# Two Gelu mixture-of-experts stages: from every expert for every token to routed tiles of 128 rows

## The diff under test

Both Gelu stages become a dispatch. Per batch element, each of 1,024 tokens has two rows (its first and its second expert), sorted by expert into 23 tiles of 128 rows (2*8 + 8 - 1). A tile is transposed, multiplied in float32 with one expert's up weights, put through Gelu once, multiplied with its down weights, and stored. Each token gathers two rows and adds them with its two weights. The dense form, its weight splitting and its routing are removed. The float32 weights are loaded once and stay in SBUF for both stages.

Where the pieces stand: in `a`, both elements are normed and routed before the first tile. In `c`, element 0 is normed and routed as tasks in attention's last unit, and its rows are scattered there; element 1 is routed beside element 0's tiles. Element 0's gather runs beside element 1's tiles. Element 1's gather, add, norm and projection run in attention's first unit (after `a`), or between the two elements' tiles of Relu stage `d` (after `c`), whose tiles now run as two separate runs of 15.

```diff
+TOP = 2
+NTG = TOP * HT + E - 1
+GKEEP = (16, 16)
 def gelu_tasks(st, nxt):
     if st is gelus[0]:
+        before = [k for b in range(B) for k in rows_of(st, b) + [t(w, b) for w in GROUTED]]
+    else:
+        before = []
+        vector.update({0: [t("stats", 2)], 2: [t("norm", 2), t("stats", 3)], 4: [t("norm", 3)], 7: [t("gpick", 1)],
+                       10: [t("gslots", 1)]})
+        tensor.update({3: [t("turn", 2)], 5: [t("turn", 3)], 6: [t("glogits", 1)], 9: [t("gcount", 1)]})
+    vector.update({40: [t("gadd", 0), (nxt, "stats", 0)], 43: [(nxt, "norm", 0), (nxt, "stats", 1)], 45: [(nxt, "norm", 1)]})
 def relu_tasks(st, nxt):
+    if st is relus[0]:
+        before = [t(w, 0) for w in ROUTED]
+        between = [(gelus[1], "gadd", 1)] + rows_of(st, 1) + [t(w, 1) for w in ROUTED]
+        runs = ((0, NTL), (NTL, B * NTL))
 def gelu_mixture_tensor(e, st, nxt):
-    for i in range(NGS + 1):
...
-                products(ps[:, fc, :], lambda a: wup[:, a, k, fc * P:(fc + 1) * P],
-                         lambda b: xp[:, b, bass.ts(tb, TB)], True, True).then_inc(MX["up_done"], 1)
...
+    for s in range(B * NTG + 2):
+        n = st["ghalf"] * NTG + s
+        if s < B * NTG:
...
+            e.transpose(ps[:, 2 + n % 2, 0:P], gxt[b][:, i, :], ident[:]).then_inc(GT["t1_done"], 1)
+        if 1 <= s <= B * NTG:
+            n1 = n - 1
+            b1, i1 = divmod(s - 1, NTG)
+            of[s - 1] = e.value_load(gexpert_of[0:1, b1, i1:i1 + 1], min_val=0, max_val=E - 1)
+            e.wait_ge(GT["xT_ready"], n1 + 1)
+            e.wait_ge(GT["weight_copied"], n1 + 1)
+            at_least(e, GT["act_done"], n1 - 1)
+            for c in range(nf):
+                mm = e.matmul(ps[:, n1 % 2, c * P:(c + 1) * P],
+                              gwup[:, n1 % 2, c * P:(c + 1) * P],
+                              gxT[:, n1 % 2, :], start=True, stop=True)
+            mm.then_inc(GT["up_done"], 1)
+        if s >= 2:
+            n2, ex = n - 2, of[s - 2]
+            e.wait_ge(GT["act_done"], n2 + 1)
+            at_least(e, GT["y_copied"], n2 - 1)
+            for c in range(nf):
+                mm = e.matmul(ps[:, 4 + n2 % 2, 0:P], ghT[:, n2 % 2, c * P:(c + 1) * P],
+                              wdn[:, bass.ds(ex, 1), c, :].rearrange("p e d -> p (e d)"), start=(c == 0), stop=(c == nf - 1))
+            mm.then_inc(GT["y_done"], 1)
+        for task in along.get(s, []):
+            task_tensor(e, *task)
 def gelu_mixture_scalar(e, st, nxt):
+        if s < B * NTG:
...
+            e.copy(gxT[:, n % 2, :], ps[:, 2 + n % 2, 0:P]).then_inc(GT["xT_ready"], 1)
+        if 1 <= s <= B * NTG:
...
+            e.activation(ghT[:, n1 % 2, :], ps[:, n1 % 2, :], ACT.Gelu).then_inc(GT["act_done"], 1)
+        if s >= 2:
...
+            e.copy(gxt[b][:, i, :], ps[:, 4 + n2 % 2, 0:P]).then_inc(GT["y_copied"], 1)
 def gelu_mixture_vector(e, st, nxt):
+            ex = e.value_load(gexpert_of[0:1, b, i:i + 1], min_val=0, max_val=E - 1)
+            at_least(e, GT["up_done"], n - 1)
+            e.tensor_copy(gwup[:, n % 2, :], wup[:, bass.ds(ex, 1), :].rearrange("p e f -> p (e f)")
+                          ).then_inc(GT["weight_copied"], 1)
 def gelu_scatter(m, b):
+    for k in range(TOP):
+        for i in range(HT):
+            e.indirect_dma_start(scratch[f"xs{b}"], bass.IndirectOffsetOnAxis(ap=gslot_of[:, b, k, i:i + 1], axis=0),
+                                 xn[:, b * HT + i, :], None).then_inc(grows_moved[b], 16)
 def top_vector(st, what, g):          # "gadd"
+    e.wait_ge(grows_moved[g], GMOVE * (2 * m + 2))
+    for k in range(TOP):
+        for i in range(HT):
+            xs = x[:, g * HT + i, :]
+            e.scalar_tensor_tensor(out=xs, in0=gyg[g][:, k, i, :], scalar=gweight[:, g, k, i:i + 1], in1=xs,
+                                   op0=ALU.mult, op1=ALU.add).then_inc(GT["added"], 1)
```

More of the change, by code:

```diff
@@ L332, in opening_tasks, with rows_of @@
             return [(st, w, g) for g in blocks for w in tasks_of(st)]
[L334 to L342, removed]
+        def rows_of(st, b):
+            return [(st, w, g) for g in range(b * NTB // B, (b + 1) * NTB // B) for w in tasks_of(st)]
@@ L356, in gelu_tasks @@
-            early = [(what, g) for _, what, g in early_tasks if st is after[0]] if after else []
+            weights = [t("gweights", b) for b in range(B)]
             if st is gelus[0]:
[L358 to L362, removed]
@@ L405, in relu_tasks @@
             along[B * NTL + 2] = [t("add", n) for n in range(HT)]
             if nxt:
-                along[B * NTL + 2] += [(nxt, w, g) for g in range(NTB // B) for w in tasks_of(nxt)]
-            return before, along
+                along[B * NTL + 2] += rows_of(nxt, 0)
+            return before, between, runs, along
         AT = {k: sem(f"att_{k}") for k in (
@@ L493, in opening @@
         def opening():
-            yield from [("s", 0, n) for n in range(NSB)]
+            second = {6: (0, 1), 10: (2,), 11: (3, 4), 15: (5,), 16: (6,), 20: (7,)}
+            for n in range(NSB):
+                yield ("s", 0, n)
+                yield from [("second", 0, k) for k in second.get(n, ())]
             yield from [("returned", 0, n) for n in range(NRE)]
+        second_tasks = [(gelus[0], "gadd", 1)] + rows_of(stage_of["attention"], 1) + [(stage_of["attention"], "qkv", 1)]
+        assert len(second_tasks) == 8
         closing = [("pv", -1, NST - 1), ("ocopy", -1, 1), ("oturn", -1, 1)]
@@ L533, in _ @@
-            sp.dma_start(earlier[:], t_in["earlier"].partition_broadcast(P)).then_inc(consts_in, 16)
-            gelu_weights(gelus[0], range(1, 2))
-            sp.dma_start(x[:, TPB:NT, :], x_dram[:, TPB:NT, :]).then_inc(x_in, 16)
-            sp.dma_start(xn[:, TPB + HT, :], t_in["before"]).then_inc(x_in, 16)
-            gelu_weights(gelus[0], range(2, SLOTS))
+            sp.dma_start(x[:, TPB:HT, :], x_dram[:, TPB:HT, :]).then_inc(x1_in, 16)
+            sp.dma_start(rb[0][:], t_in["rb0"].partition_broadcast(P)).then_inc(route_in, 16)
@@ new lines, in _, with gelu_fetch @@
+            sp.wait_ge(pool_step, 1)
+            clear(0)
+            for ex in range(0, E, 2):
+                sp.dma_start(wup[:, ex:ex + 2], t_in["up0"][:, ex:ex + 2]).then_inc(weights_in, 16)
+                sp.dma_start(wdn[:, ex:ex + 2], t_in["dn0"][:, ex:ex + 2]).then_inc(weights_in, 16)
+            def gelu_fetch(m, b):
+                sp.wait_ge(grows_moved[b], GMOVE * (2 * m + 1))
+                if m == 1 and b == 0:
+                    sp.wait_ge(AT["max_done"], NSB * NU)
+                    sp.wait_ge(AT["st_done"], 2 * NST * (NU - 1))
+                if m == 1 and b == 1:
+                    sp.wait_ge(AT["proj_added"], NTB)
+                for g, (i0, i1) in enumerate(GLOADS):
+                    sp.dma_start(gxt[b][:, i0:i1, :], scratch[f"xs{b}"][i0 * P:i1 * P, :].rearrange("(i p) d -> p i d", p=P)
+                                 ).then_inc(xt_in[b][g], 16)
@@ L837, in relu_mixture_tensor @@
             nf = F1 // P
-            before, along = relu_tasks(st, nxt)
+            before, between, runs, along = relu_tasks(st, nxt)
             for task in before:
@@ new lines, in relu_mixture_tensor @@
+            for first, last in runs:
+                if first > 0:
+                    for task in between:
+                        task_tensor(e, *task)
+                for s in range(first, last + 3):
+                    n = st["half"] * NTL + s
+                    if s < last:
+                        b, i = divmod(s, NTL)
+                        if i == 0:
+                            at_least(e, RT["xT_ready"], n)
+                            if b == 0:
+                                keep(KEEP[0])
+                                e.wait_ge(rows_moved[b], MOVE * (2 * m + 1))
+                            keep(KEEP[1 + b])
+                            e.wait_ge(RT["slots_ready"], st["half"] + b + 1)
+                        g = [i0 <= i < i1 for i0, i1 in LOADS].index(True)
+                        if i == LOADS[g][0]:
+                            e.wait_ge(xt_in[b][g], 16 * (len(gelus) + m + 1))
+                        at_least(e, RT["xT_ready"], n)
+                        e.transpose(ps[:, 5, 0:P], xt[:, b, i, :], ident[:]).then_inc(RT["t1_done"], 1)
+                    if first + 1 <= s <= last:
+                        n1 = n - 1
+                        b1, i1 = divmod(s - 1, NTL)
+                        of[s - 1] = e.value_load(expert_of[0:1, b1, i1:i1 + 1], min_val=0, max_val=E - 1)
+                        e.wait_ge(RT["xT_ready"], n1 + 1)
+                        at_least(e, RT["h_copied"], n1 - 1)
+                        e.matmul(ps[:, n1 % 2, 0:F1], xsT[:, n1 % 2, :], up1[:, bass.ds(of[s - 1], 1), :].rearrange("p e f -> p (e f)"),
+                                 start=True, stop=True).then_inc(RT["up_done"], 1)
+                    if first + 2 <= s <= last + 1:
+                        n2 = n - 2
```

(70 more changed lines are left out.)

886 lines of the change are left out of this document (331 added, 555 removed).

## The computation

```python
logits = x_flat @ router_w + router_b
probs = jax.nn.softmax(logits, axis=-1)
top_w, top_idx = jax.lax.top_k(probs, TOP_K)            # TOP_K = 2
comb = jnp.sum(top_w[..., None] * jax.nn.one_hot(top_idx, E, dtype=x.dtype), axis=1)
for e in range(E):
    h = jax.nn.gelu(x_flat @ expert_up[e].T, approximate=False)
    output = output + comb[:, e:e + 1] * (h @ expert_down[e].T)
...
x = x + 0.5 * _L0_ffn_ref(_layernorm(x), ...)           # stages a and c
x = x + 0.5 * _L1_ffn_ref(_layernorm(x), ...)           # stages d and f: one expert per token
```

## The kernel as it stood

| | |
|---|---|
| time, median of 3 runs | 1359.68 us (1359.09 to 1371.06) |
| the profiled execution's own time (its span) | 1389.3 us |
| TensorE matmul busy | 1105.4 us (80%) |
| VectorE, ScalarE, GpSimd busy | 939.3, 775.9, 754.5 us |
| matmuls of the Gelu stages (both, line 782) | 196.3 + 196.1 us |
| granted TensorE clock, 100 to 200 us (stage `a`) | 1.00 |
| granted TensorE clock, 340 to 600 us (attention) | 0.86 |

### One profiled run, no edit

One profiled execution on the slowest core, in us unless ns is written; L12 is line 12 of the kernel. 1 busy time (PEld: TensorE's weight loads), 2 busy tenths in 40 slices (PEclk: granted clock), 3 DMA queues, 4 the chain that ended last, 5 costly groups with the idle time before them and its releaser, 6 DMA issues. The chain is left out here.

```text
span 1389.3 us, 26829 instructions
## 1 busy us (share of the span) xinstructions
PE 1105.4 (80%) x9728; PEld 712.6 (51%) x9728; DVE 939.3 (68%) x2104; ACT 775.9 (56%) x1511; POOL 754.5 (54%) x659
## 2 busy tenths in 40 slices
PE   5899998588888888688999969553688888884783
PEld 4677775122222222266788746322566666654562
DVE  7867867777777776478777723456578888885332
ACT  6868864136565666677877714236555665541231
POOL 4876686643332321188667661623378888781322
PEclk9999999559898979899999989775779999875896
DMA  8200000301211110011000012103311111101122
GB/s 238 67 17 1 1 1 0 61 6 26 31 31 31 32 31 0 1 61 61 1 1 1 0 60 67 51 6 119 81 38 39 41 39 40 32 14 67 58 78 65
DMA packets 92154, 55.39 MB, mean 40 GB/s; under 512 B 54253, under 2 KB 85749, under 8 KB 91128
## 3 DMA queue, kind: packets, MB, share of 16 engines
q1 hardware_dynamic: 89975, 49.48, 13.4%
q0 software_dynamic: 2048, 4.20, 1.0%
HBM read 31.06 MB, written 14.20 MB: 33 GB/s over the span
## 5 line engine op out<-in xcount | busy, mean ns | idle before, releaser
L1606 POOL TENSOR_TENSOR arena<-arena 128x512 f32<-128x512 f32 x126 | 214.7, 1724 | 87.0 <-ACT arena L1326 35.8
L1643 POOL TENSOR_TENSOR hr<-arena,hr 128x512 fp32r<-128x512 f32 x128 | 183.2, 1439 | 63.3 <-ACT hr L1226 61.8
L782 PE MATMUL ps<-xp,wup 128*128 128x512 f32 x768 | 196.3, 406 | 15.2 <-POOL wup L1617 8.5
L1326 ACT ACTIVATE arena<-ps 128x512 f32<-128x512 f32 x256 | 142.9, 597 | 108.1 <-PE ps L1029 103.7
L782 PE MATMUL ps<-hr,wdn 128*128 128x512 f32 x768 | 196.1, 404 | 8.2 <-issue 5.5
L1226 ACT ACTIVATE arena<-ps 128x512 f32<-128x512 f32 x256 | 160.0, 625 | 75.7 <-PE ps L782 75.4
L1282 ACT ACTIVATE arena<-ps 128x1024 f32<-128x1024 f32 (+1 forms) x192 | 149.1, 810 | 89.9 <-PE ps L935 88.7
L1892 DVE TENSOR_TENSOR hr<-arena,hr 128x512 fp32r<-128x512 f32 x128 | 132.3, 1048 | 74.3 <-ACT hr L1226 74.1
L782 PEld LDWEIGHTS ps<-xp,wup 128*128 128x128 f32 x768 | 147.2, 195 | 49.4 <-POOL wup L1617 10.7
L2025 DVE TENSOR_TENSOR arena<-arena,ps 128x1024 f32<-128x1024 f32 x189 | 154.2, 857 | 18.1 <-PE ps L1042 17.7
L782 PEld LDWEIGHTS ps<-hr,wdn 128*128 128x128 f32 x768 | 143.7, 189 | 39.0 <-issue 11.2
(11 more groups left out here) (239 smaller groups left out, 1885.0 us busy)
## 6 DMA issues: line engine op xcount, KB each, us to landing
arena<-up_dram SPq DMA_DIRECT2D x16, 256.0 KB, 3.0
arena<-dn_dram SPq DMA_DIRECT2D x16, 256.0 KB, 3.4
ys_rows<-arena SPq DMA_DIRECT2D x8, 320.0 KB, 2.5
arena<-up_dram SPq DMA_DIRECT2D x2, 1024.0 KB, 4.8
arena<-dn_dram SPq DMA_DIRECT2D x2, 1024.0 KB, 6.9
arena<-xs_rows SPq DMA_DIRECT2D x4, 512.0 KB, 4.8
b_parts<-arena SPq DMA_DIRECT2D x1, 1536.0 KB, 5.1
dt_parts<-arena SPq DMA_DIRECT2D x1, 1536.0 KB, 6.4
```

The lines of the kernel that those rows point to most:

```text
L782: mm = e.matmul(out, left(a), right(b), start=(first and n == 0), stop=(last and n == 2))
L1326: e.activation(to, ps[:, 4 + n % 2, :].rearrange("p (d m t) -> p t m d", d=DBK, t=TU), ACT.Exp, scale=-1.0).then_inc(SC["decay_ready"], 1)
L1606: e.tensor_tensor(hsf[t % 3][:, cols], decayf[u % 2][:, t4 * W + cols.start:t4 * W + cols.stop], hsf[(t - 1) % 3][:, cols], ALU.mult).then ...
L1643: e.tensor_tensor(hr[:, i % 2, 1, fc, :], hid[:, i % 2, fc, :], hr[:, i % 2, 0, fc, :], ALU.subtract).then_inc(MX["rest_pool"], 1)
```

## Forecast, written ahead of the run

The prediction took TensorE to bound both Gelu stages; -50 (stage a) + 5 (attention) - 75 (stage c) + 38 (Relu stage d) = -82 us gave 1278 us, range 1228 to 1335 us.

## Measured

Run time went down by 6.9%.

| | before | after |
|---|---|---|
| time, median | 1359.38 us (1358.71 to 1371.06, 4 runs) | 1269.12 us (1267.33 to 1271.13, 4 runs) |
| ratio | | 0.9306, 95% interval 0.9257 to 0.9356 |
| profiled span | 1389.3 us | 1266.6 us |

The account below looks back on a forecast made before the run.

Parts of the forecast that it names:

- Both Gelu stages are bound by TensorE.: Gelu stages a and c: TensorE work, some 218 and 209 us on the path, replaced by 46 tiles each.
- A tile of 2.7 us: Gelu stages a and c: eight float32 products and a transpose take 2.7 us per tile, 124 us per stage.
- The rival, 3.6 us a tile: Gelu tiles at 0.36 us per product: 83 us more, about 1361 us; chances: within 1% 0.06, slower 0.04.
- The opening at 55 us: Stage a: norms, routing, 16 scatters at 0.95 us and a load put the first tile at about 55 us.
- Stage c starts at once.: Stage c, after attention: starts without delay, ends near 722 us with small bubbles from tasks, saves 75 us.
- The forecast's own places, 801 and 722 us: End of stage c: about 801 us before the change, near 722 us after it; the sum takes 75 us saved.
- Attention's first unit, 10 us: Attention's first unit, after stage a: takes on 10 us of element 1's work; the sum has +5 us.
- The hole in Relu stage `d`, 38 us: Between the two elements' tiles: add, norms, routing, 8 scatters and a load leave TensorE idle about 38 us.
- Attention's clock: No term in the sum; only the slow case had about 1375 us if idle stretches also lower the clock.

## Review

### Why the prediction was right

The forecast was 1278 us and the time 1269 us. The main cause is the one named: the Gelu stages are TensorE work, and the dispatch has less than half of it. A dense stage issues 768 matmuls that take 0.255 us each, 196 us; a dispatched stage issues 46 tiles of 1.90 us, 87 us. All of this saving comes from the rows left out: 46 tiles of 128 are 5,888 rows in place of 16,384 (8 experts for 2,048 tokens). A row's product itself became no cheaper: 0.224 us for 128 columns in float32 is 1.75 ns a column, three fp32r products of 512 columns at 0.255 us are 1.50 ns. Stage `a`, opening included, ended 77 us earlier and stage `c` became 102 us shorter. When each tile was given four more products, it lengthened by 0.89 us, exactly their time, and when Gelu was taken twice in each tile, its 1.90 us did not change.

Point by point:

- **"Both Gelu stages are bound by TensorE."** True of the trace, and too simple. With a third of the dense matmuls left out the kernel before gained 13 us, with one of its two Gelus left out 20 us, with both 55 us (18, 10 and 51 us by the length of the two Gelu stages in the traces). TensorE was the first of several limits that lay close together: 6.0 us a step for TensorE, 5.9 us for what was left with a third of the matmuls gone, a chain over ScalarE and VectorE. The change gains so much because it cuts all of them at once: ScalarE had 194 us less to do, VectorE 205 and GpSimd 182 us less. The 59 busy microseconds of 60 show the first limit only, and a forecast by TensorE's work alone came out because the other engines' work fell with it.
- **A tile of 2.7 us.** This is the term that was mis-sized: it measured 1.90 us, and 2.2 and 2.35 us with the tasks put between (102 us in `a`, 108 in `c`, for 46 tiles each). The estimate took 2.05 us for eight products, the length of a group that stands alone; in a stream the next group begins before the last record's end, every 0.224 us a product, 1.8 us for eight. It then added 0.4 us of waits seen in the Relu tiles. An undisturbed Gelu tile has no such wait.
- **The rival, 3.6 us a tile.** The strongest case against took 0.36 us a product from a group of four records of the Relu stage. It read a group's length as a pace. In the Gelu tiles groups overlap: each of eight records (four products) is 1.06 us long and the next begins 0.9 us after its start.
- **The opening at 55 us.** The first tile of stage `a` began at 49.6 us. Sixteen scatters at 0.96 us, plus 0.3 us between them, took 20 us and not 15.
- **"Stage c starts at once."** Wrong by 15 us (70.1 instead of 55.4 us from attention's last score to the stage's first tile). Element 0's slots were ready at 526.4 us, and GpSimd's 16 scatters then filled 527 to 547 us, so TensorE waited for 11.4 us and ran 4.2 us of filler. One indirect transfer every 1.26 us was the price of the start. (The forecast's own places, 801 and 722 us, are 79 us apart, while its sum takes 75 us; the stage became 102 us shorter.)
- **Attention's first unit, 10 us.** It was named, but the sum has 5 us for it and for attention's opening together. It measured 24 us. In the trace the second element's add, norms and projection stand between the score blocks, and GpSimd's 22 us of work on element 1 starts at 211 us, 32 us after the first score, where before it started 1 us after it. With these tasks moved six places forward the unit became only 4 us shorter, so what holds the rest is not shown.
- **The hole in Relu stage `d`, 38 us.** Right: the stage lengthened by 39 us against a second trace of the kernel before, and TensorE's first tile of the second run stood at 749.6 us, 35 us after the first run's last product. With the second element's add, norms and routing moved beside the first run's tiles, and one VectorE operation away from a GpSimd memset, the stretch from stage `c`'s end to the scan was 15 us shorter.
- **Attention's clock.** Not in the sum. From its first probability product to its last score attention took 230 to 245 us in the traces of all kernels, at a granted clock over 295 to 480 us between 0.94 and 0.83, means of a clock that goes between its two levels, 2.4 GHz (1.00) and 1.2 GHz. Here the two traces compared, the kernel before and the kernel after (window, length, busy us of PE, PEld, DVE, ACT and POOL, clock, DMA share, GB/s):

```profile
295.00:480.00 185.00, 154.88 (x1166) 45.50 (x1162) 145.98 (x492) 116.75 (x161) 70.00 (x149) 0.94 0.16 29
```

```profile
295.00:480.00 185.00, 159.35 (x1107) 46.43 (x1100) 138.20 (x457) 111.61 (x153) 55.32 (x114) 0.84 0.15 27
```

The whole stretch of attention took 229.9 and 244.1 us. The clock goes with it and not the change: the kernel before took 244.3 us in its other trace, at 0.84, and the kernel after with more products in each tile 229.8 us at 0.94. Whether the change makes the lower clock more likely stays open: it was 0.83 or 0.84 in six of nine traces of the kernel after and its variants, and 0.84 to 0.94 in five of the kernel before and its variants.

So the error on the tile and the opening (54 us too pessimistic over both stages) was nearly cancelled by three costs that the sum lacked: 24 us in the first unit, for which it had 5 at most, 15 us at `c`'s start, and 14 us of clock. The mechanism of the gain was right; that the forecast came within 9 us is in good part luck.

On the memset: the Trainium skill, page "SBUF — State Buffer", section "SBUF: two separate sides", says that VectorE and GpSimd share a pair of SBUF ports as an exclusive lock, which a VectorE operation takes in a two-port mode or with two SBUF inputs (the latter only against a GpSimd operation that reads SBUF), and that the loser blocks for the whole instruction. The traces agree in the main: a VectorE operation from SBUF to SBUF of 8 elements a partition ended within 0.03 us of the memset's end in three traces, after 14.76, 12.72 and 1.24 us, and copies out of PSUM did not wait (0.42 us). In the first of them it outlasted the end of one memset and the start of the next, so it waited for two GpSimd operations. That the operation runs in a two-port mode is not shown, nor why a reciprocal of the same size just ahead of it, beside the first memset, took only 0.20 us.

### What to carry to other kernels

An engine that is busy for 59 of 60 us is the first limit and says nothing of the second. Busy time alone does not find the second either: in the dense stage VectorE and ScalarE were busy for 4.8 us of a step and GpSimd for 4.2, against TensorE's 6.0, and yet a third of the matmuls less left a step at 5.9 us, since the engines wait for one another. To learn what a cut of one engine's work brings, leave that work out and measure. Where a tile's products cover the hand-overs, as they do here in an undisturbed tile, the costs of a dispatch lie at the seams: one indirect transfer per 128 rows at 1.26 us, in series, ahead of the first tile, and the chain add, norm, route, scatter, load wherever one element's result is needed before the next stage can begin. Before filling such a hole, look at what the other engines run there: with the second run of Relu tiles begun 12 us sooner, a VectorE operation of 8 elements then waited 14.76 us for a GpSimd memset, and the scan behind began no sooner.

### What the runs showed of the hardware that was not expected

- A VectorE operation of 128x8 float32, SBUF to SBUF, lasted 14.76 us beside a GpSimd memset, 12.72 us in a second kernel and 1.24 us in the kernel after, and ended with the memset each time; away from a memset it took 0.17 us in the kernel after. The reciprocal just ahead of it, of the same size, took 0.20 us while the memset ran.
- Float32 products of 128x128x128 stream at 0.224 us each with a new weight tile each time (clock 1.00); issuing each twice with the same weights gave the same 0.22 us.
- The granted clock in attention differed between executions of one program, 0.80 and 0.89 over the same 1548 matmuls, and the stretch took 283 and 269 us. How the clock comes to differ, no run shows.
